# Ten of 238 gather groups fetched as raw rows in the opening, their factor looked up on TensorE

## What was changed

The first 10 groups (70 gathers) don't use the table. In the opening Pool gathers raw float32 rows of x for them, three gathers a chunk, into three landing slots that share memory with weights loaded later; SP stores each chunk to a `stash` in HBM, one between two x loads from the fourth on. In the first 60 key tiles, five bodies of 12, each body has ten groups gathered as before and two stashed ones. For a stashed group the factor `c` of each source comes from a one-hot of the source's low 7 bits times `c` in three bf16 parts (TensorE), and VectorE picks the column of the high bits; the one-hot of destinations is multiplied by it, and the raw rows are summed with float32 products. Some weights, and those of the middle between key and pair stage, are loaded later than before. The remaining 38 key tiles have a gathered group each; the pair stage keeps its number of groups.

```diff
+NS = 10
+NSE = NS * K
+SCH = 3
+SCHUNKS = [(t, min(SCH, NSE - t)) for t in range(0, NSE, SCH)]
+LANDS = 3
...
+        def pool_stash(pool, n):
+            t, k = SCHUNKS[n]
+            slot = n % LANDS
+            wait(pool, S[f"so{slot}"], n // LANDS * 16)
+            stand(pool)
+            for j in range(k):
+                pool.indirect_dma_start(land[:, slot, j, :], None, x,
+                                        bass.IndirectOffsetOnAxis(ap=sidx[:, t + j:t + j + 1], axis=0)
+                                        ).then_inc(S[f"sg{slot}"], 16)
+        def sp_stash(sp, n):
+            t, k = SCHUNKS[n]
+            slot = n % LANDS
+            sp.wait_ge(S[f"sg{slot}"], n // LANDS * (16 * SCH) + 16 * k)
+            stand(sp)
+            sp.dma_start(stash[:, t:t + k, :], land[:, slot, 0:k, :]).then_inc(S[f"so{slot}"], 16)
...
+        def pe_stash_look(pe, n, bank, ks, added):
+            pe.wait_ge(S["s_ohT"], n + 1)
+            if 0 in ks:
+                wait(pe, S["acc"], added)
+            else:
+                pe.wait_ge(S["s_c"], n * K + ks[0])
+            for at_, k in enumerate(ks):
+                for v in range(3):
+                    last = nc.tensor.matmul(pb[bank][:, at_ * NT:at_ * NT + NT], ohT[:, k, :], c3[:, v, :],
+                                            start=(v == 0), stop=(v == 2))
+            last.then_inc(S["s_lk"], 1)
+        def dve_stash_scale(dve, n, bank, ks):
+            dve.wait_ge(S["s_lk"], 2 * n + (1 if 0 in ks else 2))
+            for at_, k in enumerate(ks):
+                nc.vector.scalar_tensor_tensor(lkj[:, k, :], iota[:, 0:NT], shi[:, ds(n * K + k, 1)],
+                                               pb[bank][:, at_ * NT:at_ * NT + NT], ALU.is_equal, ALU.mult,
+                                               accum_out=csrc[:, k:k + 1]).then_inc(S["s_c"], 1)
+        def pe_stash_sum(pe, n, slot, added):
+            pe.wait_ge(S["s_raw"], n * 16 + 16)
+            pe.wait_ge(S["s_oh"], 2 * n + 2)
+            pe.wait_ge(S["acc"], added)
+            for k in range(K):
+                for c in range(2):
+                    last = nc.tensor.matmul(AGG[slot][:, c, :], raw[:, k, c * P:c * P + P], ohc[:, k, :],
+                                            start=(k == 0 and c == 0), stop=(k == K - 1 and c == 1),
+                                            skip_group_check=True)
+            last.then_inc(S["s_agg"], 1)
...
-            for c in range(NCH):
+            order = [c + NCA * k for c in range(NCA) for k in range(2)] + list(range(2 * NCA, NCH))
+            for at_, c in enumerate(order):
                 load_x(c)
+                if at_ >= 3:
+                    sp_stash(sp, at_ - 3)
+            stored = NCH - 3
...
+            while stored < len(SCHUNKS) - LANDS:
+                sp_stash(sp, stored)
+                stored += 1
...
                 sp.wait_ge(S["t_lo"], u + 1)
                 sp.dma_start(table[u * UT * P:(u + 1) * UT * P, :].rearrange("(k p) f -> p k f", p=P),
                              tb[:, u % SLOTS, :, :]).then_inc(t_out[u % SLOTS], 16)
+            while stored < len(SCHUNKS):
+                sp_stash(sp, stored)
+                stored += 1
+            sp_stash_written(sp)
+            for to, of in last:
+                sp.dma_start(to, of).then_inc(S["late_w"], 16)
...
+            pool.wait_ge(S["sidx0"], 16)
+            for n in range(len(SCHUNKS)):
+                pool_stash(pool, n)
...
-                for g in range(NG + 1):
+                for g in range(NG + 1 - NS):
                     pool_group(pool, g, size_of(g))
```

More of the change, by code:

```diff
@@ L74 @@
 NRC = 3
-NWEIGHTS = 18
+NWEIGHTS = 13
+NLATE = 5
+NS = 10
+NSE = NS * K
+ZA = NS
+BT = 12
+NB = NS // 2
+TQ = (NT - ZA - 2) // 2
+SCH = 3
+SCHUNKS = [(t, min(SCH, NSE - t)) for t in range(0, NSE, SCH)]
+LANDS = 3
 def limits_hold():
@@ L103, in build @@
     zsum = nc.dram_tensor("zsum", (NPAD + P, D), F32, kind="Internal").ap()
+    stash = nc.dram_tensor("stash", (P, NSE, D), F32, kind="Internal").ap()
+    srow = nc.dram_tensor("srow", (NS, P * K), F32, kind="Internal").ap()
     ctx = ExitStack()
@@ L140, in build @@
         mp = sb("mp", [P, 2, 2 * D])
-        w1 = sb("w1", [P, 2, 6, P])
+        w13 = sb("w13", [P, LANDS * SCH * D])
+        w1 = w13[:, 0:12 * P].rearrange("p (c m n) -> p c m n", c=2, m=6)
+        w3 = w13[:, 12 * P:12 * P + 3 * D].rearrange("p (r n) -> p r n", r=3)
+        land = w13[:, :].rearrange("p (s k d) -> p s k d", s=LANDS, k=SCH)
         w2s = sb("w2s", [P, 2, P])
         w2e = sb("w2e", [P, 4, 64])
-        w3 = sb("w3", [P, 3, D])
         gw = sb("gw", [P, 2, 4])
@@ L188, in build @@
         assert at[0] <= 9856
+        at[0] = 5192
+        raw, srcB = cut(K * D, K, D), cut(GE)
+        ohT_f, ohc_f = cut(GE // 2), cut(K * W)
+        ohT, ohe = (v.rearrange("p (k n) -> p k n", k=K) for v in (ohT_f.bitcast(BF16),
+                                                                   ohT_f[:, 0:K * W // 2].bitcast(BF16)))
+        ohc = ohc_f.rearrange("p (k n) -> p k n", k=K)
+        lkj = ohc_f.bitcast(BF16)[:, 0:K * NT].rearrange("p (k n) -> p k n", k=K)
+        csrc = cut(K)
+        zero_t = cut(2 * P, 2, P)
+        c3 = cut(3 * NT // 2).bitcast(BF16).rearrange("p (v n) -> p v n", v=3)
+        at[0] = 9288
+        shi, slo, s_i, s_j = cut(NSE), cut(NSE), cut(NSE).bitcast(I32), cut(NSE).bitcast(I32)
+        pcol = cut(1)
+        assert at[0] <= 9800
         at[0] = 0
@@ L243, in build @@
             "g_idx g_gat g_e g_ch g_sum g_copy g_sc g_zero g_clear g_ztr g_zld g_zcp g_oh g_ab g_dps").split()}
+        for stashed, loose in (("s_src", "g_idx"), ("s_raw", "g_gat"), ("s_ohT", "g_e"), ("s_lk", "g_sum"), ("s_c", "g_ch"),
+                               ("s_oh", "g_copy"), ("s_agg", "g_ztr"), ("s_acc", "g_zcp")):
+            S[stashed] = S[loose]
         def stand(e):
@@ L261, in pool_group @@
             for j in range(k):
-                n = g * K + j
+                n = (g + NS) * K + j
                 pool.indirect_dma_start(G[:, s * K + j, :], None, table,
@@ L286, in pe_group, with dve_group_add @@
             last.then_inc(S["agg"], 1)
-        def dve_group_add(dve, g, s):
+        def dve_group_add(dve, g, s, stashed=0):
             dve.wait_ge(S["agg"], g + 1)
             wait(dve, S["acc"], g)
-            b, = first_columns(base_i[0:1, ds(g, 1)], mybir.EngineType.DVE, NPAD)
+            wait(dve, S["s_acc"], stashed)
+            b, = first_columns(base_i[0:1, ds(g + NS, 1)], mybir.EngineType.DVE, NPAD)
             win = zT[:, :, ds(b, W)]
             nc.vector.tensor_tensor(win, win, AGG[s], ALU.add).then_inc(S["acc"], 1)
+        def pool_stash(pool, n):
[7 more added lines that the diff above has]
+                                        ).then_inc(S[f"sg{slot}"], 16)
@@ new lines, in sp_stash, with sp_stash_written, sp_stash_sources @@
+        def sp_stash(sp, n):
[4 more added lines that the diff above has]
+            sp.dma_start(stash[:, t:t + k, :], land[:, slot, 0:k, :]).then_inc(S[f"so{slot}"], 16)
+        def sp_stash_written(sp):
+            for slot in range(LANDS):
+                sp.wait_ge(S[f"so{slot}"], 16 * len(range(slot, len(SCHUNKS), LANDS)))
+        def sp_stash_sources(sp, n):
+            wait(sp, S["s_ohT"], n)
+            stand(sp)
+            sp.dma_start(srcB, srow[ds(n, 1), :].to_broadcast([P, GE])).then_inc(S["s_src"], 16)
@@ new lines, in sp_stash_rows, with dve_stash_who @@
+        def sp_stash_rows(sp, n):
+            wait(sp, S["s_agg"], n)
+            stand(sp)
+            sp.dma_start(raw, stash[:, ds(n * K, K), :]).then_inc(S["s_raw"], 16)
+        def dve_stash_who(dve, n):
+            dve.wait_ge(S["s_src"], n * 16 + 16)
+            wait(dve, S["s_oh"], 2 * n)
+            nc.vector.tensor_scalar(ohT, srcB.rearrange("p (n k) -> p k n", k=K), pcol, None,
+                                    ALU.is_equal).then_inc(S["s_ohT"], 1)
+        def pe_stash_look(pe, n, bank, ks, added):
[9 more added lines that the diff above has]
+            last.then_inc(S["s_lk"], 1)
@@ new lines, in dve_stash_scale, with dve_stash_onehot @@
+        def dve_stash_scale(dve, n, bank, ks):
[4 more added lines that the diff above has]
+                                               accum_out=csrc[:, k:k + 1]).then_inc(S["s_c"], 1)
+        def dve_stash_onehot(dve, n):
+            dve.wait_ge(S["s_c"], n * K + K)
+            nc.vector.tensor_tensor(ohe, dloc[:, ds(n * K, K)].unsqueeze(2).to_broadcast([P, K, W]),
+                                    iota_w[:, :].unsqueeze(1).to_broadcast([P, K, W]),
+                                    ALU.is_equal).then_inc(S["s_oh"], 1)
+            dve.wait_ge(S["s_oh"], 2 * n + 1)
+            nc.vector.tensor_tensor(ohc, ohe, csrc.unsqueeze(2).to_broadcast([P, K, W]),
+                                    ALU.mult).then_inc(S["s_oh"], 1)
@@ L296, in dve_polish, with dve_stash_add @@
```

(158 more changed lines are left out.)

12 lines of the change are left out of this document (6 added, 6 removed), and 3 rows, old and new, of the table S.

## What the kernel has to compute

```python
edge_index = jnp.stack([src, dst])
xn = _layernorm(x, axis=-1)
x = x + gnn(xn, edge_index, ...) + mix(xn[None], ...)[0]
x = x + ffn(_layernorm(x, axis=-1)[None], ...)[0]

# gnn:
H = l2_normalize_rows(xn)
deg = segment_sum(1, dst); dinv = rsqrt(deg)
msg = (H @ W_gcn)[src] * (dinv[src] * dinv[dst])[:, None]
z_local = segment_sum(msg, dst) + b_gcn
z_global = beta / n * (H @ (H.T @ H) @ W_V)
out = l2_normalize_rows(relu(z_local + z_global))

# mix: k, v are instance-normed per head; 8 heads of 64
dots = einsum('bhnd,bhne->bhde', k, v)
out = einsum('bhnd,bhde->bhne', q, dots) / N
```

## Where the time went without the edit

| what | value |
| --- | --- |
| median of 3 runs | 2382.51 us |
| the profiled execution | 2378.71 us, span 2376.5 us |
| busy: PE, DVE, ACT, Pool | 80%, 57%, 40%, 67% |
| chain that ended last: Pool, issue, PE, DVE | 50%, 22%, 14%, 8% |
| Pool, 0 to 160 us | 0 gathers |
| PE busy, 400 to 600 us (key stage) | 164.79 of 200 us, clock 0.91 |
| PE busy, 1400 to 1600 us (pair stage) | 182.94 of 200 us, clock 0.97 |
| DMA share, 0 to 160 us; 400 to 800 us | 0.68; 0.59 |

### Profiler output for the unedited kernel

The page is one execution under the profiler, slowest core; times in us unless marked ns, Lnnn a source line. Parts: engine busy times, 40 slices in busy tenths (PEclk is TensorE's granted clock), DMA queues, the critical chain, the costliest instruction groups (busy, mean ns, idle before and its releaser), DMA issues.

```text
span 2376.5 us, 52121 instructions
## 1 busy us (share of the span) xinstructions
PE 1912.9 (80%) x16720; PEld 1370.4 (58%) x16720; DVE 1359.6 (57%) x4694; ACT 949.5 (40%) x2520; POOL 1603.1 (67%) x1669
## 2 busy tenths in 40 slices
PE   4018888878788888875898998989999899899877
PEld 4005555555555555554676666666666666666655
DVE  8894444444444444433566666656656666566544
ACT  6774333343343343421343443434434334343323
POOL 0017777777777777777777777777767767777770
PEclk9999989999999998987999999999999999999989
DMA  8386656566565556555566565665656666566660
GB/s 265 134 284 174 172 163 172 166 170 171 165 171 164 169 164 173 167 161 160 165 177 178 166 180 168 177 175 169 177 165 172 176 169 171 168 179 174 171 171 18
DMA packets 181081, 405.87 MB, mean 171 GB/s; under 512 B 34036, under 2 KB 100639, under 8 KB 180879
## 3 DMA queue, kind: packets, MB, share of 16 engines
q0 software_dynamic: 106304, 326.67, 49.0%
q1 hardware_dynamic: 74574, 76.76, 10.0%
HBM read 371.23 MB, written 32.07 MB: 170 GB/s over the span
## 4 chain that ended last, share of the span: by engine, by line
POOL 50%; issue 22%; PE 14%; DVE 8%; DMA 4%; ACT 1%; SPq 1%; DVEq 0%; POOLq 0%; ACTq 0%
POOL G L263 50%; DMA G<-table,sidx 3%; PE bank L659 3%; PE bank L282 3%; PE bank L527 2%; PE bank L810 1%; DVE arena L1465 1%; DVE G L1470 1%; PE bank L520 1%; DVE wg L1318 1%; DVE G L1312 1%; PE bank L648 1%; PE bank L778 1%; PE bank L807 1%; DMA zT<-in_x 0%
## 5 line engine op out<-in xcount | busy, mean ns | idle before, releaser
L263 POOL DMA_INDIRECT G<-table,sidx x1661 | 1602.4, 965 | 713.0 <-issue 691.6
L282 PE MATMUL bank<-oh,G 128*128 128x64 bf16 x9966 | 375.7, 202 | 294.6 <-DMA G<-table,sidx 294.4
L282 PEld LDWEIGHTS bank<-oh,G 128*128 128x128 bf16 x9966 | 350.4, 104 | 350.2 <-DMA G<-table,sidx 265.7
L347 PE MATMUL bank<-wkv,arena 128*128 128x512 f32 x784 | 385.9, 638 | 0.0
L659 PE MATMUL bank<-arena,w 128*128 128x256 f32 x1176 | 291.0, 400 | 0.0
L373 DVE TENSOR_REDUCE arena<-arena 128x16 f32<-128x1024 f32 x98 | 119.5, 1220 | 260.5 <-ACT arena L358 260.5
L659 PEld LDWEIGHTS bank<-arena,w 128*128 128x128 f32 x1176 | 231.2, 200 | 58.0 <-issue 24.6
L347 PEld LDWEIGHTS bank<-wkv,arena 128*128 128x128 f32 x784 | 158.5, 214 | 160.5 <-issue 160.5
L668 ACT ACTIVATE arena<-bank,hb 128x256 f32<-128x256 f32 x294 | 123.0, 469 | 276.3 <-PE bank L659 276.1
L527 PE MATMUL bank<-mp,arena 128*128 128x512 f32 x392 | 187.2, 600 | 0.0
L294 DVE TENSOR_TENSOR zT<-zT,bank 128x128 f32 x238 | 68.4, 287 | 158.9 <-PE bank L282 115.4
(11 more groups left out here) (241 smaller groups left out, 2824.3 us busy)
## 6 DMA issues: line engine op xcount, KB each, us to landing
G<-table,sidx POOLq DMA_INDIRECT x1661
arena<-in_x SPq DMA_DIRECT2D x194, 128.0 KB, 2.9
table<-G SPq DMA_DIRECT2D x49, 384.0 KB, 2.5
out_rows<-arena SPq DMA_DIRECT2D x97, 128.0 KB
zT<-in_x SPq DMA_DIRECT2D x13, 896.0 KB, 11.3
wkv<-in_w_kvT SPq DMA_DIRECT2D x1, 1024.0 KB, 6.5
arena<-in_dst_t SPq DMA_DIRECT2D x1, 830.5 KB, 4.5
sidx<-in_src_t SPq DMA_DIRECT2D x1, 830.5 KB, 6.6
```

The lines of the kernel that those rows point to most:

```text
L263: pool.indirect_dma_start(G[:, s * K + j, :], None, table, bass.IndirectOffsetOnAxis(ap=sidx[:, n:n + 1], axis=0)).then_inc(S[f"gat{s}"], 16)
L282: last = nc.tensor.matmul(AGG[s][:, c, :], G[:, s * K + j, o_:o_ + P], oh[:, s, j, :], start=(j == 0 and part == 0 and c == 0), stop=(j == ...
L347: last = nc.tensor.matmul(pb[bank][:, :], ttk[:, s, c, :], wkv[:, c, half * INNER:(half + 1) * INNER], start=(c == 0), stop=(c == 1))
```

## Expected

Pool's indirect gathers were taken to pace the kernel almost throughout. Removing 70 saves 90.7 us, less 10 for stalls, 15 for the opening and 3 for weights: 63 us, from 2382.5 to 2320 us, range 2290 to 2350.

## Measured

Change in run time: -1.4%.

The changed kernel takes 2349.2 us (median of 4 runs, 2344.61 to 2354.02) against 2381.86 for the kernel before: a ratio of 0.986, interval 0.9831 to 0.9889, so about 33 us faster. The prediction was 2320 us, 62 us faster, range 2290 to 2350.

A forecast was written before the change was run, and what follows sets the result against it.

The forecast's parts named there:

- Pool paces the kernel, and 70 gathers are worth 90.7 us: Opening's end almost to program's end: one gather every 1.296 us; taking 70 out of the key stage saves 90.7 us.
- The opening comes 15 us later: Opening: SP waits for chunks between x loads and stores 21 before the first table store; last table store 15 us later.
- the last table store's slip: End of the opening: the last table store, at 163.6 us before, was estimated to come 15 us later.
- A gather beside bf16 VectorE work is stretched, so chunks may need 8 us: Opening's counting: gathers take 1.30 us instead of 0.95 beside bf16 operations; chunks of three may need 8 us instead of 4.
- Stalls in the bodies: Five bodies of key tiles: TensorE's added work barely fits Pool's pace; 10 us given back for stalls.
- 3.7 and 1.1: TensorE, per stashed group: 28 float32 instructions take 3.7 us, 21 lookup products about 1.1 us.
- a sum that fits on average (87.5 against 90.7 us a body): Bodies of twelve key tiles: TensorE needs 87.5 us in all against Pool's 90.7, so it fits, barely.
- The middle's weights, loaded later, cost 3 us: Weights of the middle, before loaded at the key stage's end: their move gives back 3 us.
- The strongest way to a slower kernel: TensorE paces 60 key tiles at 9.07 us each while the opening grows 25 us: 2408 us; slower given 0.07.
- both large terms: The larger amounts given back: 15 us for the later opening and 10 us for stalls over five bodies.

## Looking back

### Why the prediction was right in its direction and too high in its gain

The main cause of the outcome. Pool's gathers pace the kernel, and the change takes 70 of 1,661, ten groups of seven, out of the paced stretch: they are fetched in the opening as raw rows, in chunks of three gathers that SP stores to HBM, and the key stage sums them from there (the stashed groups). In the traces the key stage, first to last window add, fell from 868.1 to 798.8 us, 69 us, while the pair stage stayed at 1278.0 and 1276.5 us. Over half of that was given back in the opening, where the first window add came 36 us later (217.5 after 181.4). The span fell by 32 us, the median by 33.

Point by point:

- Pool paces the kernel, and 70 gathers are worth 90.7 us: right. The key stage ran at 8.95 us a group, so ten groups are worth 89.5 us, and the pair stage kept its time.
- The opening comes 15 us later: this is the step that failed by most. The mechanism was right, SP waiting for chunks between x loads and storing them ahead of the table stores, but the term was 29 us to the first table gather (194.1 after 164.7) and 36 to the first window add. With no raw gathers and chunk stores in the opening the first table gather started at 162.8 us, and the kernel took 2319.3 us, 0.9761 of the kernel before instead of 0.986. I had counted only the last table store's slip, as one lump, and not followed the two places where VectorE is fed by SP: 15.6 us of waits for x rows, then 13.6 us for a free table slot.
- What of it was SP's order was shown by letting Pool store the chunks itself: 2328.7 us, ratio 0.9779, some 19 us faster with the same bytes, and the first table gather 20 us earlier. What was traffic was shown by moving the later chunk stores between the table stores: the 13.6 us wait vanished, but a table store then took 5.4 us to land instead of 2.4, and 2346.5 us is no measurable gain. In the changed kernel SP's order had kept the two streams apart.
- A gather beside bf16 VectorE work is stretched, so chunks may need 8 us: only in part. Gathers of 3.57 us stand beside the counting's runs, but the 24 chunks took 117 us from first to last gather, 4.9 us each.
- Stalls in the bodies, the five loop bodies of 12 key tiles with ten gathered and two stashed groups each, cost 10 us: mis-sized, and the 10 us were put in without a row behind them. The key stage lost 20 us against Pool's pace from its first add, 27 from the first table gather, and in the bodies Pool was held for 19 us by TensorE, not at all before. I had sized the products well, 3.1 us for a sum and 1.3 us for the lookups of a stashed group against 3.7 and 1.1. But a sum that fits on average (87.5 against 90.7 us a body) doesn't fit at each tile: Pool has only two slots to run ahead in, and most of its waits, nine of the twelve over 0.7 us and 14.8 of the 19 us, come some 10 us behind the stashed sums (a sum at 441.8 us, the wait at 452.3; 537.9 and 548.4; 584.0 and 594.5). Leaving six sevenths of the sums and two thirds of the lookups out brought some 10 us of the bodies back; leaving all stashed work out gave 2329.8 us, about 17 us less from the first table gather to the last key add.
- A part that I had not priced: the gathers of the bodies were longer, 979 ns on average instead of 957, 7.4 us in 50 groups. They stayed so with TensorE's products thinned (978 ns) and fell to 967 ns with all stashed work left out.
- The middle's weights, loaded later, cost 3 us: they cost nothing to be seen. From the last key add to the last add the time is 1.5 us shorter.
- The strongest way to a slower kernel, TensorE at 9.07 us a tile through 60 tiles, didn't come: the 60 tiles took 472 us, 7.9 us each.

So 62 us forecast less 21 in the opening less 11 in the key stage, with 2 back behind it, is the 32 us of the spans. The median lies 0.8 us inside the range's upper end, and two of the four runs lie above it, at 2352.09 and 2354.02 us: that the range held, with both large terms too small, is luck. Still open is what lengthens the gathers of the bodies, and how much of the 17 us is VectorE's steps and loads rather than products. Of the 10 us of the key stage's loss that stay without any stashed work, Pool's waits behind tiles that sum no gathered group are 5.2 and longer gathers 3.3; another spacing of the groups was not tried.

### What to carry to other kernels

Work moved off a paced engine into an idle stretch is paid for by the queue that must serve it there: follow each transfer in that queue's program order to the engines it feeds, and price every wait, not only the last one. Filling an idle engine beside a stage that already keeps the DMA engines nearly busy (shares of 0.97, 0.90 and 0.78 in the three windows of 20 us from 100 to 160 us, where the kernel before stores its table) moves part of the cost rather than removes it. When two buffers are all that the pacing engine may run ahead, check that the added work fits between two of its turns; an average over twelve tiles hides the stall.

### What the runs showed of the hardware that was not expected

A gather that starts together with a run of back-to-back bf16 VectorE operations can be held up until the whole run is over. In the changed kernel's opening (timeline of VectorE and Pool):

```profile
25.32 2.92 DVE L1498 TENSOR_SCALAR G<-arena 128x256 bf16<-128x256 bf16 x21
25.48 3.57 POOL L336 DMA_INDIRECT w<-in_x,sidx  x1 [0.30 <-issue]
...
42.73 3.39 DVE L1498 TENSOR_SCALAR G<-arena 128x256 bf16<-128x256 bf16 x21
43.37 0.94 POOL L336 DMA_INDIRECT w<-in_x,sidx  x1 [0.30 <-issue]
```

The first gather starts 0.16 us into its run, takes 3.57 us instead of 0.95 and ends 0.8 us after the run; three more that start between 0.15 us ahead of a run and 0.17 us into it take 3.19 to 3.58 us. The other run finds a gather already 0.6 us under way (it started at 42.12 us). There all gathers pass at 0.94 to 0.95 us, the one shown among them though it starts inside the run, and the run takes 3.39 us instead of 2.92, so now VectorE is the one that waits. The Trainium skill, page "SBUF — State Buffer", section "Who interferes with whom", says that VectorE in its two-port modes and GpSimd share a pair of ports, that whoever issues first holds it for the whole instruction, and that a DMA described by GpSimd is starved meanwhile. The trace agrees in both directions (3.57 against 0.95 us, 3.39 against 2.92 us), though no row shows in which mode the operations ran. It differs in how long the hold lasts, and the measurement decides: the first gather was held over a run of 21 instructions rather than one.

After a loop's jump back to a body of 12 unrolled tiles VectorE stood idle for 5.35 us with nothing to wait for that the profile shows. Gaps of 5.2 to 6.0 us follow both jumps in all five kernels that loop over bodies with stashed work, some of them put down to TensorE by the profile. With the bodies written out they are gone, though the time gained isn't shown; with the loop kept and the stashed work left out they are gone too, so the jump alone doesn't make them, and what does stays open. And the DMA engines were full when the chunk and table streams met (399 GB/s at a share of 1.05 in a window with Pool storing the chunks), with a store's landing doubled from 2.4 to 5.2 us.
